# The mLSTM layer: order of the decays and the square on ScalarE, of the heads' variance on VectorE and of their scaling on GpSimd

## What was changed

On ScalarE, the decays of block s+1 stand ahead of the square of block s-1. On VectorE, the variance moves from block s-1 to block s-2 and to the place right behind the heads of s-1, and the weights stand ahead of the addition to X. On GpSimd, the scaling of the heads moves from block s-1 to s-2 and stands ahead of the finishing of the next layer's moments; the masking stays last. No operation is added or taken away.

```diff
--- before.py
+++ after.py
@@ -1895,10 +1895,10 @@
             if inside(s + 1):
                 qk(s + 1, 1 - u)
                 vo(s + 1, 1 - u)
+            if inside(s + 1):
+                decay(s + 1, 1 - u)
             if inside(s - 1):
                 square(s - 1, 1 - u)
-            if inside(s + 1):
-                decay(s + 1, 1 - u)
             if inside(s):
                 avc(s, u)
             if inside(s - 2):
@@ -2031,14 +2031,14 @@
         def step(s, u):
             if inside(s - 1):
                 heads(s - 1, 1 - u)
+            if inside(s - 2):
+                variance(s - 2, u)
+            if inside(s):
+                weights(s, u)
             if inside(s - 3):
                 update(s - 3)
-            if inside(s):
-                weights(s, u)
             if inside(s - 2):
                 gate_out(s - 2, u)
-            if inside(s - 1):
-                variance(s - 1, 1 - u)
             if inside(s - 3):
                 self.moments_next(dve, s - 3, 1 - u)
 
@@ -2089,10 +2089,10 @@
         def step(s, u):
             if inside(s - 1):
                 centre(s - 1, 1 - u)
+            if inside(s - 2):
+                scale(s - 2, u)
             if inside(s - 4):
                 self.scale_next(pool, s - 4, u)
-            if inside(s - 1):
-                scale(s - 1, 1 - u)
             if inside(s + 1):
                 causal(s + 1, 1 - u)
```

## What the kernel has to compute

```python
q, k, v = (heads(x @ W) for W in (Wq, Wk, Wv))   # NH = 4 heads of DH = 32
lf_cum = cumsum(log_sigmoid(fg))
log_D = where(causal, lf_cum[i] - lf_cum[j] + ig[j], -inf)
m = max(log_D)
C = (q @ k.T / sqrt(DH)) * exp(log_D - m)
h = (C @ v) / (maximum(abs(C.sum()), exp(-m)) + 1e-6)
mu = h.mean(-1); var = ((h - mu) ** 2).mean(-1)  # for each head
hn = (h - mu) * rsqrt(var + 1e-6) * norm_w
x = x + (sigmoid(x @ Wo) * hn) @ Wdown
```

## Where the time went without the edit

| what | value |
|---|---|
| time, median of three runs | 1871.81 us (1866.36 to 1895.64) |
| the profiled execution: own time, span | 1871.53 us, 1869.8 us |
| busy share PE, DVE, ACT, POOL | 80%, 74%, 55%, 59% |
| output gating of the mLSTM (L2023, DVE), first and last start | 1308.7 us, 1540.7 us, 32 times |
| one output gating, median | 414 ns |
| granted clock, 1350 to 1425 us and 1425 to 1500 us | 0.80, 0.99 |
| ScalarE, 1476.52 to 1476.90 us | tanh of the output gate, L1866, 0.38 us |

### Its profile

How to read it: one execution, slowest core, us unless ns; L and a number is a source line. 1 busy time by engine, 2 the same in 40 slices (tenths; PEclk the granted TensorE clock), 3 DMA queues, 4 the chain that set the end, 5 groups by cost and what they waited for, 6 DMA issues and landing times. The chain is left out here.

```text
span 1869.8 us, 39726 instructions
## 1 busy us (share of the span) xinstructions
PE 1487.7 (80%) x10450; PEld 1359.2 (73%) x10450; DVE 1375.9 (74%) x4037; ACT 1022.9 (55%) x2524; POOL 1101.8 (59%) x1749
## 2 busy tenths in 40 slices
PE   6399999767773999997627999476999986259996
PEld 6289999656662999996516999475777765259996
DVE  7759999779996688886855777654777766537775
ACT  2288888523321888884214667323756742036764
POOL 3527787768882245543574666621766873746665
PEclk9999999889995999998668999756988976579998
DMA  5110110091001111102112221301112200122220
GB/s 180 30 41 30 36 34 18 2 254 23 0 1 35 35 35 35 34 13 94 36 51 60 65 65 50 94 8 60 69 69 69 72 32 20 56 59 66 65 53 13
DMA packets 93268, 96.18 MB, mean 51 GB/s; under 512 B 12072, under 2 KB 75709, under 8 KB 92576
## 3 DMA queue, kind: packets, MB, share of 16 engines
q1 hardware_dynamic: 83168, 76.70, 14.3%
q0 software_dynamic: 9920, 17.35, 2.8%
HBM read 63.75 MB, written 33.78 MB: 52 GB/s over the span
## 5 line engine op out<-in xcount | busy, mean ns | idle before, releaser
L1305 DVE TENSOR_TENSOR choice_hlo<-choice_h,choice_hhi 128x512 fp32r<-128x512 f32 x256 | 172.4, 714 | 49.0 <-ACT choice_hhi L1182 48.0
L1174 ACT ACTIVATE choice_h<-banks 128x512 f32<-128x512 f32 x256 | 152.3, 600 | 61.8 <-PE banks L1087 48.0
L843 POOL DMA_INDIRECT rt_rows<-X,top_slot x128 | 128.3, 1003 | 90.5 <-DVE top_slot L766 52.1
L796 DVE SCALAR_TENSOR_TENSOR top_h<-top_silu,top_xs,banks 128x176 f32<-128x176 f32 x364 | 128.5, 394 | 56.4 <-ACT top_silu L643 56.1
L1085 PE MATMUL banks<-choice_xin_hi,ec_w_hi 128*128 128x256 f32 x512 | 146.7, 286 | 6.1 <-ACT choice_xin_lo L1167 4.7
L643 ACT ACTIVATE top_silu<-banks,top_xs 128x352 f32<-128x352 f32 x182 | 100.9, 554 | 88.4 <-PE banks L562 88.4
L1098 PE MATMUL banks<-choice_hhi,ec_w_hi 128*128 128x256 f32 x512 | 145.6, 284 | 2.9 <-DVE choice_hlo L1305 2.9
L1182 ACT ACTIVATE choice_hhi<-choice_h 128x512 fp32r<-128x512 f32 x256 | 146.5, 625 | 0.0
L1087 PE MATMUL banks<-choice_xin_hi,ec_w_lo 128*128 128x256 f32 x512 | 144.8, 283 | 0.0
L1086 PE MATMUL banks<-choice_xin_lo,ec_w_hi 128*128 128x256 f32 x512 | 144.6, 282 | 0.0
L1100 PE MATMUL banks<-choice_hhi,ec_w_lo 128*128 128x256 f32 x512 | 143.2, 280 | 0.0
(11 more groups left out here) (305 smaller groups left out, 5511.8 us busy)
## 6 DMA issues: line engine op xcount, KB each, us to landing
choice_token_row<-choice_tokens SPq DMA_DIRECT2D x64, 256.0 KB, 3.2
mlstm_run_row<-mlstm_run SPq DMA_DIRECT2D x32, 512.0 KB, 3.6
rt_rows<-rt_blank SPq DMA_DIRECT2D x2, 6188.0 KB, 36.0
top_xs<-rt_rows SPq DMA_DIRECT2D x182, 68.0 KB, 1.9
X<-in_x SPq DMA_DIRECT2D x8, 512.0 KB, 6.8
ec_stage<-in_ec_w SPq DMA_DIRECT2D x2, 2048.0 KB, 12.5
X<-rt_y SPq DMA_DIRECT2D x8, 512.0 KB, 6.9
rt_rows<-X,top_slot POOLq DMA_INDIRECT x128, 2.3
```

Source lines behind the costliest of these rows:

```text
L1174: act.activation(self.h[:, c, :], self.ph[c][:, :], ACT.Gelu).then_inc(self.gelu_done, 1)
L1305: dve.tensor_tensor(flat(self.hlo), self.h[:, c, :], flat(self.hhi).bitcast(F32), ALU.subtract).then_inc(self.hlo_done, 1)
```

## Forecast, written ahead of the run

The loop through heads, scaling and gating was taken as the bound: 3.45 + 2.61 + about 0.4 + 0.87 + 0.05, about 7.35 us. 0.38 us more in 32 steps, about 12, taken as 10, gave 1882 us, range 1867 to 1897.

## On the chip

The kernel now needs 1.1% more time.

| | before | after |
|---|---|---|
| median of ten executions | 1890.19 us (1866.36 to 1898.87) | 1896.67 us (1893.92 to 1900.63) |
| span of the profiled execution | 1869.8 us | 1889.4 us |
| ratio after / before | | 1.0109, 95% interval 1.008 to 1.0137 |

The ratio leaves out the executions of the kernel before that stand over 1.5% above its fastest (1895 us and more), while the medians hold them; this is why the medians are closer than the ratio says. In all comparisons of this study the kernel before was timed 42 times, from 1863.42 to 1898.87 us with a median of 1880.9 us; in 14 of them it took 1893.68 us or more, as long as the kernel after, which never came under 1891 us. By the ratio the kernel after is slower by about 1%.

A forecast was written before the change was run, and what follows sets the result against it.

The forecast's parts named there:

- Decays ahead of the square bring at most 0.06 us a step: On ScalarE, running the decays without the square's wait gains at most about 0.06 us a step, the idle time there.
- rival: VectorE's wait mostly absorbed, projections setting slow-clock pace: loop 0.06 us shorter, about 1869 us; no chance of its own given.
- The new loop of 7.35 us: From heads through centring, GpSimd's scaling, gating and next layer's moments back to heads: about 7.35 us a step.
- the gating, the moments and the handover: Loop terms after the scaling: about 0.4 us gating, 0.87 us next layer's moments, 0.05 us handover.
- the term: Extra time per step from the gating moving from slack onto the loop: 0.38 us.
- Steps at a lower clock lose somewhat less: Steps at lower granted clock, bound more by TensorE, lose somewhat less, so about 12 us was taken as 10.
- 32 steps at an unchanged clock: The sum over the mLSTM's steps: 0.38 us more in each of 32, about 12 us.

## Looking back

### Why the prediction was right in its direction and short in its size

The prediction said slower by about 10 us, at 1882 us; the median was 1896.67 us and the ratio 1.0109, about 20 us. The main cause of the measured outcome is the one it named. The scaling of the heads on GpSimd (2.61 us) moved into the same step as the gating that reads it, so VectorE waited there 32 times, 46.8 us in all, where it had waited once, and the loop of gating, moments, heads, centring and scaling set the pace: 7.54 us a step at full clock instead of 6.97. With this move alone the kernel took 1895.87 us; with the whole change and the scaling cut by 1.45 us (a multiplication in place of the power) it took 1853.71 us. That is 10.8 us less than the kernel before took with the same shorter scaling (1864.51 us), so the new order loses only because the scaling is so long.

**Decays ahead of the square bring at most 0.06 us a step: mis-sized, without effect on the outcome.** The 0.06, with which the prediction also priced its rival, was read from the end of the tanh (1476.90) to the start of the square (1476.96). ScalarE starts its next operation before the profile's end of the last: decays that follow a tanh with nothing to wait for start 0.26 us after its start, where the square had started 0.44 us after. These are the two rows of the kernel after:

```profile
1470.94 0.38 ACT L1866 ACTIVATE mlstm_o_tanh<-banks 128x256 f32<-128x256 f32 x1
1471.20 0.51 ACT L1874 ACTIVATE mlstm_log_decay<-mlstm_run_row,mlstm_aT 128x256 f32<-128x256 f32 x1
```

The wait was nearer 0.18 us. With the scaling cut, the change's full-clock step was 6.79 us against 6.97, that same 0.18. The kernel before with the scaling cut shows the same loop from the other side: there the square started 0.63 us after the tanh, 0.19 us later than before, and the step was 7.16 us, 0.19 us longer. The wait of the gating hid the gain; the new order on ScalarE was not run by itself. (The rival's sum was off by a little too: 32 times 0.06 us from 1871.81 us ends at 1870 us and not at 1869.)

**The new loop of 7.35 us: the right loop, 0.19 us too short.** The terms of the prediction add up to 7.38 us and not to 7.35. In the kernel after, gatings start 7.54 us apart at full clock. From the start of the heads to the start of the mean on GpSimd it took 2.78 us against 2.56 before. The maximum with `emT` on 128x8 (L2005) took 0.57 us beside GpSimd's masking, which started at 1467.69, where it took 0.17 us in the full-clock steps before. There is also a gap of 0.09 us between centring and scaling that the sum lacked. Against these stand 0.15 us too much for the gating, the moments and the handover: 1.17 us from the end of the scaling to the next heads, and not 1.32. 7.38 + 0.22 + 0.09 - 0.15 = 7.54. So the term is 0.57 us more a step and not 0.38.

The Trainium skill, page "SBUF — State Buffer", section "SBUF: two separate sides", says that VectorE and GpSimd share one pair of ports under an exclusive lock, also for a VectorE operation with two SBUF inputs beside a GpSimd operation that reads SBUF. The trace agrees for L2005, which has two: 0.17 us in the full-clock steps before and 0.54 to 0.57 us beside GpSimd's masking. It does not agree for the power on GpSimd, which reads SBUF too: the absolute value of the sums (L2002), also with two SBUF inputs, took 0.17 us beside it in the kernel before. One of them ran from 1480.45 to 1480.62 us, within this row:

```profile
1479.07 1.64 POOL L2084 TENSOR_TENSOR mlstm_n<-mlstm_n,minus_half 128x8 f32<-128x8 f32 x1
```

**Steps at a lower clock lose somewhat less: they lose nothing.** Where the clock falls in every second step, two steps took 17.07 us before and 17.06 us after. So the price of a longer loop applies to the full-clock steps alone. 0.57 us in each of 32 steps would be 18.2 us, close to the measured 20; that would be the right number by luck.

**The step that failed: 32 steps at an unchanged clock.** The sum multiplied a price by the steps and took the clock as given. In the profiled pair the mean granted clock from 1310 to 1530 us went from 0.90 to 0.83. In the kernel before, 16 of the 31 steps between gatings took 6.97 us. At 0.57 us more they would cost 9.1 us more; the same 16 steps took 18.7 us more in the kernel after. The other 9.5 us of these, by subtraction and in this one pair of executions, come with the lower clock: a step costs 8.53 us where the clock falls in every second one. The remaining 15 steps took 4.2 us more, of which 3.3 us lie in the first two and the last four, and their cause is not shown.

Whether the lower clock needs TensorE to wait for the gating was tested by adding to the kernel before a GpSimd addition whose result nothing reads. With one wait of the gating in 32, as before, it had a clock of 0.82 and took 1896.32 us. So no wait of the gating in every step is needed. How much of a time such a clock costs this run does not say, as its full-clock steps were 8.14 us: 16 steps at 1.17 us more are 18.7 of the 25.4 us that its mLSTM steps took more. Nor is it shown that a step of 7.54 us is enough: with a 128x8 operation of 0.20 us in the place of that addition, the kernel before took 1891.30 us, with executions from 1874 to 1900 us.

What stays open is what makes TensorE's clock hold. The order of step lengths does not explain it alone: with the power in the scaling replaced by a multiplication (1.45 us less on GpSimd), the kernel before had full-clock steps of 7.16 us and a mean clock of 0.94 from 1310 to 1530 us, against 6.97 us and 0.90 without that edit. The Trainium skill, page "TensorE: Matmul & The Clock Gate", section "HAM oscillation — how this bites in real kernels", tells of a clock that falls in idle gaps of TensorE. Waits do not order the two kernels here: from 1310 to 1530 us the longest wait of a TensorE matmul was 0.63 us in the kernel after and 1.1 us before, TensorE was busy for 201.2 us of the 220 in both, and the kernel with the shorter longest wait had the lower clock.

### What to carry to other kernels

Before a producer is moved a step later, look for who reads it in that step. Slack of one step is spent once, and when it is gone the whole producer chain on the slow engine (here 2.61 us on GpSimd for a 128x8 power and one wide operation) stands in the reader's loop. Price ScalarE's and VectorE's handovers from start to start, as the ends in the profile overlap the next start. And where the granted clock alternates, a step's length has two prices: its own, and the stretches at full clock that it may cost; compare the clock of many executions, not one.

### What the runs showed of the hardware

- The granted clock settled into falls in every second step for long stretches in the kernel before, in the kernel after and with either operation added on GpSimd. Two steps then took about 17.1 us (17.02 to 17.15) in all four, though the full-clock steps are 6.97 us before, 7.54 us after and 8.14 us with the larger addition. With the change and the shorter scaling such a pair took 16.71 us.
- An unchanged kernel, the one before, took 1863.42 to 1898.87 us in 42 executions, with a mean granted clock of the whole execution of 0.880 in the shortest and of 0.862 to 0.865 in those over 1893 us for which it is on record.
- A maximum or an addition of a constant on 128x8 took 0.17 us on VectorE, and 0.54 to 0.57 us beside GpSimd's masking; the reciprocal of the same size took 0.20 us with and without it. The absolute value of the sums, 128x8 too, took 0.17 us beside GpSimd's power and, in the kernel before with the shorter scaling, 0.52 us beside the masking. The loop of these operations moved by 0.2 to 0.5 us a step when GpSimd's work shifted against it. Less work on GpSimd made the step of the kernel before longer (6.97 to 7.16 us).
- The power on 128x8 took 1.65 us on GpSimd and the multiplication of the same tiles 0.20 us.
